# Products of zeros ahead of the first real one, and layer 0's weights in two halves, in a four-layer graph network

**Trace summary.** How to read it: one execution, slowest core, us unless ns; L and a number is a source line. 1 busy time by engine, 2 the same in 40 slices (tenths; PEclk the granted TensorE clock), 3 DMA queues, 4 the chain that set the end, 5 groups by cost and what they waited for, 6 DMA issues and landing times.

```text
span 592.8 us, 14345 instructions
## 1 busy us (share of the span) xinstructions
PE 560.8 (95%) x4150; PEld 411.6 (69%) x4150; DVE 498.6 (84%) x2246; ACT 432.4 (73%) x1163; POOL 288.9 (49%) x412
## 2 busy tenths in 40 slices
PE   4799999999999999999999999999999999999873
PEld 1356667777777777777777777777777777777652
DVE  3968788898898889988988888889888898888774
ACT  3367777767877787777777877777778777777644
POOL 1446555544554455445544554455445544554423
PEclk9999999999999999999999999999999999999997
DMA  8620202020210212121111212121000000000012
GB/s 331 264 90 1 91 1 91 1 91 2 70 33 24 74 54 72 55 72 55 30 43 55 73 55 71 55 72 34 22 19 19 20 19 20 20 19 20 19 37 89
DMA packets 16972, 33.85 MB, mean 57 GB/s; under 512 B 1536, under 2 KB 9984, under 8 KB 16768
## 3 DMA queue, kind: packets, MB, share of 16 engines
q1 hardware_dynamic: 16752, 32.41, 16.5%
q10 hardware_dynamic: 144, 0.52, 0.3%
HBM read 24.54 MB, written 8.39 MB: 56 GB/s over the span
## 4 chain that ended last, share of the span: by engine, by line
PE 89%; DVE 5%; ACT 2%; issue 2%; DMA 1%; POOL 1%; POOLq 0%; DVEq 0%; ACTq 0%
PE bank L775 61%; PE bank L860 5%; PE bank L845 4%; PE bank L901 4%; PE bank L833 3%; PE bank L819 3%; PE bank L799 2%; PE bank L810 2%; PE bank L825 2%; PE bank L794 1%; DVE x L562 1%; DMA x<-in_w 1%; PE bank L898 1%; POOL x L415 0%; DVE bst L548 0%
## 5 line engine op out<-in xcount | busy, mean ns | idle before, releaser
L775 PE MATMUL bank<-w_hi,xt 128*128 128x256 f16 (+3 forms) x1792 | 397.6, 297 | 15.9 <-DVE xt L644 9.2
L775 PE MATMUL bank<-w_lo,xt 128*128 128x256 f16 (+3 forms) x896 | 263.1, 297 | 0.0
L775 PEld LDWEIGHTS bank<-w_hi,xt 128*128 128x128 f16 x1792 | 173.9, 100 | 81.6 <-issue 12.5
L415 POOL TENSOR_TENSOR x<-x,s 128x256 f32<-128x256 f32 x64 | 46.6, 729 | 191.7 <-ACT s L501 191.7
L775 PEld LDWEIGHTS bank<-w_lo,xt 128*128 128x128 f16 x896 | 88.0, 98 | 42.1 <-issue 1.4
L548 DVE BATCH_NORM_STATS2 bst<-x 128x6 f32<-128x256 f32 x256 | 106.2, 415 | 2.7 <-POOL x L415 1.7
L409 POOL TENSOR_TENSOR rstd<-veps,minus_half 128x4 f32<-128x4 f32 x78 | 80.8, 1036 | 23.6 <-DVE veps L741 16.9
L501 ACT ACTIVATE s<-s 128x256 f32<-128x256 f32 x64 | 26.7, 417 | 71.9 <-DVE s L665 71.9
L562 DVE SCALAR_TENSOR_TENSOR x<-bank,pcol,x 128x256 f32<-128x256 f32 x128 | 60.8, 479 | 6.1 <-PE bank L775 0.3
L481 ACT ACTIVATE s<-bank 128x512 f32<-128x512 f32 x64 | 38.2, 597 | 32.0 <-PE bank L775 31.9
L418 POOL TENSOR_TENSOR nat<-x,nat 128x256 f16<-128x256 f32 x64 | 42.9, 671 | 37.3 <-ACT nat L523 37.3
(11 more groups left out here) (107 smaller groups left out, 1078.3 us busy)
## 6 DMA issues: line engine op xcount, KB each, us to landing
x<-in_x SPq DMA_DIRECT2D x16, 512.0 KB, 4.7
out_x<-x SPq DMA_DIRECT2D x32, 256.0 KB, 2.3
xt_f<-in_x_t SPq DMA_DIRECT2D x15, 512.0 KB, 4.3
adj<-in_adj_t SPq DMA_DIRECT2D x16, 256.0 KB, 4.4
adj<-in_w SPq DMA_DIRECT2D x1, 1024.0 KB, 9.3
x<-in_rows SPq DMA_DIRECT2D x1, 768.5 KB, 7.5
x<-in_w ACTq DMA_DIRECT2D x1, 512.0 KB, 4.4
xt_f<-in_x_t SPq DMA_DIRECT2D x2, 256.0 KB, 4.8
```

Source lines behind the costliest of these rows:

```text
L415: gp.tensor_tensor(x[:, g, :], x[:, g, :], s0[:, g % 2, 0:D], ALU.add).then_inc(res_done[0], 1)
L775: m = mm(dst, left(a), right(b), start=first and n == 0, stop=last and n == 2, skip_group_check=True)
```

**Starting point.**

- time, median of 3 (lowest, highest): 595.55 us (595.01, 597.35)
- the profiled execution: time, span: 594.73 us, 592.8 us
- busy: TensorE, VectorE, ScalarE, GpSimd: 560.8, 498.6, 432.4, 288.9 us
- TensorE busy in 0 to 4, 4 to 8, 8 to 12, 12 to 16 us: 0.00, 0.35, 3.31, 2.98 us
- TensorE busy in 16 to 20, 20 to 24, 24 to 28, 28 to 32 us: 2.49, 3.31, 3.31, 4.00 us
- TensorE busy in 100 to 500 us: 400.00 us
- granted clock of TensorE, mean: 0.994
- DMA, 4 to 24 us: all 16 engines busy, 377 to 412 GB/s

**Reference program.**

```python
def _L0_gnn_ref(x, adj, W):
    deg = jnp.sum(adj, axis=-1, keepdims=True)
    agg = jnp.einsum('bij,bjf->bif', adj, x) / jnp.maximum(deg, EPS)
    cat = jnp.concatenate([x, agg], axis=2)
    out = jnp.einsum('bnf,of->bno', cat, W)
    return jax.nn.relu(out)

x = _layernorm(x + _L0_gnn_ref(x, adj, L0_gnn_W), axis=-1)
x = _layernorm(x + _L1_gnn_ref(...), axis=-1)
x = _layernorm(x + _L2_gnn_ref(...), axis=-1)
x = _layernorm(x + _L3_gnn_ref(...), axis=-1)
```

**Change tried.** TensorE first computes thirteen products of a zeroed tile (128x128 by 128x512, float16) into the bank `b_gate`, which is overwritten later. Layer 0's weights are loaded by two DMAs, one for each half `c` of the features, with a semaphore each. ScalarE and VectorE split graph 0's x before the weights, no longer after them, and TensorE's first product of layer 0 waits for each half of the weights by itself.

```diff
+WARM = 13
...
+        idle_f = sb("idle_f", [P, 2 * D], F16)
...
-        w0_loaded = sem("w0_loaded")
+        w0_loaded = [sem(f"w0_loaded{c}") for c in range(C)]
...
 # ScalarE
-            act.dma_start(w0_f, w0_in).then_inc(w0_loaded, 16)
+            act.dma_start(w0_f[:, 0, :], w0_in[:, 0, :]).then_inc(w0_loaded[0], 16)
+            act.dma_start(w0_f[:, 1, :], w0_in[:, 1, :]).then_inc(w0_loaded[1], 16)
             sc.preload_act_table(ACT.Exp)
-            for c in range(C):
-                act.wait_ge(w0_loaded, 16)
-                sc.activation(w0[0][:, c, :], w0_f[:, c, :], ACT.Copy, scale=SCALE).then_inc(w0_ready, 1)
...
                     sc.activation(xt0[:, g % 2, 0, :], xt_f[:, g % XTF, :, :].rearrange("p c n -> p (c n)"), ACT.Copy,
                                   scale=X_SCALE).then_inc(xt0_hi, 1)
+                if s == HEAD:
+                    for c in range(C):
+                        act.wait_ge(w0_loaded[c], 16)
+                        sc.activation(w0[0][:, c, :], w0_f[:, c, :], ACT.Copy, scale=SCALE).then_inc(w0_ready, 1)
...
 # VectorE
+            v.memset(idle_f[:], 0.0).then_inc(idle_ready, 1)
             v.memset(s0[:, :, 2 * D:2 * D + 1], 1.0).then_inc(const_ready, 1)
...
-                if s == HEAD:
-                    for c in range(C):
-                        dve.wait_ge(w0_ready, c + 1)
-                        v.scalar_tensor_tensor(out=w0[1][:, c, :], in0=w0_f[:, c, :], scalar=SCALE,
-                                               in1=w0[0][:, c, :], op0=ALU.mult, op1=ALU.subtract)\
-                            .then_inc(w0_lo, 1)
...
                     v.scalar_tensor_tensor(out=xt0[:, g % 2, 1, :], in0=xt_f[:, g % XTF, :, :].rearrange("p c n -> p (c n)"),
                                            scalar=X_SCALE, in1=xt0[:, g % 2, 0, :], op0=ALU.mult, op1=ALU.subtract)\
                         .then_inc(xt0_lo, 1)
+                if s == HEAD:
+                    for c in range(C):
+                        dve.wait_ge(w0_ready, c + 1)
+                        v.scalar_tensor_tensor(out=w0[1][:, c, :], in0=w0_f[:, c, :], scalar=SCALE,
+                                               in1=w0[0][:, c, :], op0=ALU.mult, op1=ALU.subtract)\
+                            .then_inc(w0_lo, 1)
...
 # TensorE
+            pe.wait_ge(idle_ready, 1)
+            for n in range(WARM):
+                mm(b_gate[:], idle_f[:, 0:P], idle_f[:], start=True, stop=True)
             pe.wait_ge(ident_ready, 4)
...
-            def times_x(dst, part, w, a, b):
+            def times_x(dst, part, w, a, b, ready=None):
                 for c in range(C):
+                    if ready is not None:
+                        pe.wait_ge(ready, c + 1)
                     m = split_product(dst, lambda h: part(h, c), lambda h: w[h][:, c, a:b], c == 0, c == C - 1)
...
-                    if g == 0:
-                        pe.wait_ge(w0_lo, 2)
-                    times_x(b_xw0[:], lambda h, c: xt0[:, g % 2, h, c * P:(c + 1) * P], w0, 0, 2 * D)\
+                    times_x(b_xw0[:], lambda h, c: xt0[:, g % 2, h, c * P:(c + 1) * P], w0, 0, 2 * D,
+                            w0_lo if g == 0 else None)\
                         .then_inc(xw0_done, 1)
```

More of the change, by code:

```diff
@@ L226, in gnn_stack @@
         const_ready = sem("const_ready")
+        idle_ready = sem("idle_ready")
         w0_ready = sem("w0_ready")
```

**Predicted.** TensorE, busy through almost all of the middle, was taken as the bound. Of 2.9 us won at the start, 2.6 survive layer 1's weights and about 2.4 the next products; 0.5 for the second rise makes 2.9: 592.6 us, range 590.2 to 594.8.

**After the run.** New time over old: 0.9955, so close to no change.

| | before | after |
|---|---|---|
| time, median | 595.38 us | 592.78 us |
| lowest, highest | 594.98, 597.35 us | 592.25, 593.48 us |
| ratio, 95% interval | | 0.9955 (0.9941 to 0.9968) |
| profiled span | 592.8 us | 590.3 us |

A forecast was written before the change was run, and what follows sets the result against it.

The forecast's parts named there:

- A microsecond saved at the start carries through the busy middle: TensorE is busy almost all of the middle, so a microsecond saved before it carries to the end.
- First product near 6.2 us, six of them done near 7.5 (2.9 us): Layer 0's start: first product near 6.2 us, not 7.65; with the clock raised, six end near 7.5, not 10.39.
- the strongest way to a slower run: Second half of layer 0's weights lands 2 us later, behind the other queue's loads, clock low: 597.5 us; slower 0.03.
- the first step: Layer 0's first six products, forecast to end near 7.5 us instead of 10.39, 2.9 us earlier.
- Layer 1's weights cap the gain at 2.6 us, landing at 12.6: DVE's score sums, moved 2.9 us, would meet layer 1's weights, landing at 12.6; that leaves 2.6 us.
- The low clock returns: After layer 0's next products TensorE idles about 5 us, so the low clock is expected again.
- An earlier second rise gives 0.5 us: After that idle time, the clock's second rise comes slightly earlier and gives 0.5 us.
- A clock that stays high would give 2 to 3 us more: If the clock stays high or rises soon after 16 us, faster products give 2 to 3 us more (590).
- Without a rise during the zeros 0.8 us remain: If the clock doesn't rise during the starting zeros, only about 0.8 us of gain remain (594.7).
- a loss on the way to graph 2: Of the 2.6 us left at the score sums, layer 0's next products keep about 2.4.

**Why the prediction was right.**

It put the change at 592.6 us (590.2 to 594.8), and 592.78 us were measured, 2.6 us or 0.45% less than before.

The main cause: the products of zeros bring TensorE's clock up to 2.4 GHz by its first real product, and the halves with the new order let that product start up to 1 us earlier. Layer 0's first six products took 1.40 us where they had taken 2.73, and ended at 8.30 us and not 10.38; the adjacency's product took 0.71 us and not 1.24. That brings VectorE's score sums, next on the chain, 2.61 us ahead (12.61 us for 15.22), and nothing later takes it back: the adjacency's product at 42.31 us came at 39.77, one at 517.69 us came at 515.19, and the profiled span fell from 592.8 to 590.3 us.

Each part was also run alone, on a chip where the kernel before took 595.26 us. With the halves and the order, without the zeros, the kernel took 594.27 us, and the score sums moved by 1.35 us; with the zeros, in the old order and with one load, it took 593.84 us, and they moved by 1.83. On the chain the parts add up to 3.2 us and together give 2.6, since with both the second half of the weights, and to a small part the zeros themselves, hold the products back. That the zeros are needed is clear: every execution without them was slower than every one with the change. What the halves add to them is less sure than the times say (593.84 against 592.78 us): in the one profiled execution with the zeros alone the adjacency's product stood at 39.81 us, as early as with the change (the clock's second rise came sooner there), and its longer span came about behind 515 us.

Point by point:

- **A microsecond saved at the start carries through the busy middle.** Right: the lead at 40 us, 2.54 us, was 2.50 at 515 us.
- **First product near 6.2 us, six of them done near 7.5 (2.9 us).** Too much by 0.8: they were done at 8.30. The start was priced well (without zeros the first product starts at 6.30), but the sum let the six run on from there. The last three need the second half of the weights, which reached ScalarE at 6.00 us, where the one load had reached it at 5.18, and was split at 7.35. With eight zeros in place of thirteen, which ended at 4.77 us, the fourth product waited until 7.36 and the six were done at 8.19. The thirteen zeros cost the last 0.1 us: they filled the time to 6.69 us, not to 6.2, since all of them ran at the low pace. The late second half was also the strongest way to a slower run, put at 2 us with the clock low; it came 0.8 us late, with the clock high.
- **The adjacency's product.** The sum left it out; at the high clock it gives 0.5 us. It made good part of what the first step lacked.
- **Layer 1's weights cap the gain at 2.6 us, landing at 12.6.** Right in place, but not what held the change: there ScalarE had these weights by 12.29 us, and VectorE came to its score sums at 12.53 on its own. The cap is close: in the execution with more zeros in the idle stretch they landed at 12.69, and VectorE waited 0.19 us for them, until 12.71.
- **The low clock returns.** Right, with less idle time than the 5 us expected: TensorE idled for 3.65 us up to 14.62, and its granted clock was 0.72 on average in 12 to 16 us and 0.50 in 16 to 24. The Trainium skill ("TensorE: Matmul & The Clock Gate", section "HAM oscillation — how this bites in real kernels") tells of a kernel whose waits for loads put TensorE back at half rate again and again; this trace agrees with one such fall, behind a wait that work of ScalarE ended.
- **An earlier second rise gives 0.5 us.** Not in the profiled execution: the chain's lead went from 2.62 us ahead of graph 2's adjacency product (19.40 for 22.02) to 2.54 at 39.77. Where the rise came sooner, the lead did grow up to 40 us: from 1.35 to 1.97 us without the zeros, from 1.83 to 2.50 with the zeros alone. The price was fair; whether the rise comes soon differed between executions.
- **A clock that stays high would give 2 to 3 us more.** Wrong. With fifteen more products of zeros in the idle stretch the granted clock stayed at 1.00 through 28 us, the chain kept 0.5 us at most at 39.28 us, and the time was 592.66 us, the same as with the change. The error: every piece of TensorE's on the chain was priced as if the chain stayed with TensorE. Close behind ran another one, from layer 1's weights over VectorE's score sums and weight splits to GpSimd's centring of layer 2's weights (23.99 to 25.96 us), and TensorE then waited for it, 1.40 us at one place.
- **Without a rise during the zeros 0.8 us remain.** About right: without the zeros 1.0 us remained.

So the mechanism was right, and that the sum came within 0.2 us of the measured time is luck in part: it took 0.8 us too much for the first products and 0.5 for a later rise that was not there, against 0.5 too little for the adjacency's product, 0.3 for a cap that did not bind and 0.2 for a loss on the way to graph 2 that did not occur.

**What to carry to other kernels.**

Where TensorE has nothing to do until the first loads land, products of zeros cost little, and the first real products then run at the high clock. Count them so that they end when the first operands are ready: here thirteen held the first real product 0.4 us back and eight did not, though the two times cannot be told apart. Look at the pace of equal products, since a profile may show a clock of 1.00 before its first change. Price a faster piece of the chain only up to the next chain behind it: the same trick in the next idle stretch raised the clock just as well and moved the time by nothing that could be measured. When two changes serve the same start, run each alone; here 1.35 and 1.83 us gave 2.61 together.

**What the runs showed of the hardware.**

The moment at which the clock rises differs between executions: thirteen equal products of zeros, started at 1.17 us each time, at the low pace until the rise, took 5.73 us with the change, 5.30 in the kernel with the zeros alone and 4.76 in the one with more zeros in the idle stretch. The Trainium skill ("TensorE: Matmul & The Clock Gate", section "What's actually happening") says that the number of slow products at the start varies from run to run of one kernel; these three executions of different kernels, with the same first products, agree.

The clock also falls when the pipeline drains, and not always at the same place. A lead won at the start lasts to 515 us, within 0.05 us, in all five profiled executions of changed kernels, but what follows differs by up to 1.7 us:

| kernel | adjacency's product near 40 us | the same near 515 us | span | from 40 us to the end |
|---|---|---|---|---|
| before | 42.31 | 517.69 | 592.8 | 550.5 |
| with the change | 39.77 | 515.19 | 590.3 | 550.5 |
| change without the zeros | 40.34 | 515.72 | 592.5 | 552.2 |
| zeros alone | 39.81 | 515.19 | 592.0 | 552.2 |
| change with eight zeros | 38.96 | 514.33 | 590.8 | 551.8 |
| change with more zeros in the idle stretch | 39.28 | 514.65 | 590.6 | 551.3 |

So the kernel without the zeros was 1.97 us ahead of the kernel before at 515 us and only 0.3 us at the end. Windows of it near its end, then of the kernel with the whole change:

```profile
575.00:580.00 5.00, 3.38 (x21) 2.44 (x22) 2.48 (x13) 2.35 (x7) 2.02 (x2) 0.65 0.01 2
580.00:585.00 5.00, 3.60 (x19) 2.14 (x20) 3.10 (x17) 2.64 (x7) 1.01 (x1) 0.67 0.21 72
```

```profile
575.00:580.00 5.00, 3.17 (x27) 2.13 (x25) 3.29 (x17) 1.88 (x6) 1.90 (x2) 1.00 0.06 20
580.00:585.00 5.00, 2.01 (x14) 1.32 (x14) 3.74 (x19) 3.51 (x8) 2.55 (x3) 0.88 0.41 139
```

The clock there is 0.65 and 0.67 against 1.00 and 0.88. So a single span says little about a change of 1 us at the start: the chain up to 40 us shows what the start won in that execution, and the median of many what is left of it in the time. That the lower clock is all of the 1.7 us was not tried.
